# Gelu in groups of six tiles, candidate sums first, ten early zero matmuls, and layernorm scaling by ScalarE out of the bank

## The diff under test

Four things are altered. Down projection and Gelu go over six tiles at a time (`DOWNS`, 8 of them) in place of three (17). GpSimd's `sums` get their positions before all its other steps, one position earlier. `FILLED` is 10: each of the first ten attention units has one matmul of zeros, 256 columns, ahead of its transposes. And from front 2 on ScalarE no longer copies the centred tile for GpSimd to multiply: GpSimd makes only `rstd` (`front_rstd`), and ScalarE writes the scaled tile straight out of the bank (`front_xn`), with the later steps of a front one position later.

```diff
--- before.py
+++ after.py
@@ -32,15 +32,18 @@
 SET_OF = {t: g for g, tiles in enumerate(SETS) for t in tiles}
 LATE = [list(range(t, t + 3)) for t in range(0, NT - 4, 3)] + [[NT - 4, NT - 3], [NT - 2], [NT - 1]]
 LATE_OF = {t: k for k, tiles in enumerate(LATE) for t in tiles}
+DOWNS = [list(range(t, min(t + 6, NT))) for t in range(0, NT, 6)]
+DOWN_OF = {t: d for d, tiles in enumerate(DOWNS) for t in tiles}
 TS, NS = 3, 6
 XS, XSETS = 2, 6
-XRING, HRING, GRING = 4, 4, 5
+XRING, HRING, GSLOTS = 4, 4, 24
 DVE_FRONT, DVE_COPY, DVE_NORM, DVE_TAIL, DVE_PT = 2, 3, 3, 1, 5
-EARLY_FRONTS, FOLD, FILLED = 2, 0, 0
-
-
-TOK, CENTER, XNT, K, Q, V = range(6)
-FRONT = (0, 1, 4, 5, 5, 6)
+EARLY_FRONTS, FOLD, FILLED = 2, 0, 10
+
+
+TOK, CENTER, XNT, K, Q, V, XN = range(7)
+FRONT = (0, 1, 5, 6, 6, 7, 3)
+SCALED = 2
 CTXT, H2, CENTER2, XN2T, SIM = range(5)
 TAIL_AT = {0: (10, 11, 12, 14, (15, 16)), 1: (10, 11, 12, 14, (15, 16)), 2: (10, 11, 12, 14, (15, 17, 19, 21)),
            3: (11, 12, 13, 15, (17, 19, 21, 23))}
@@ -131,13 +134,13 @@
         at[pos] = (what, i)
         return pos
 
-    wish = [(2 * slot_after("first", t, 5) + (4 if t < 2 else 6), "sums", t) for t in range(NT)]
+    wish = [(2 * slot_after("first", t, 5) + (4 if t < 2 else 5), "sums", t) for t in range(NT)]
     for k, tiles in enumerate(LATE[:-2]):
         j = slot_after("second", tiles[-1], 5)
         after = 2 * j + 10 if k < len(LATE) - 3 else 2 * slot_after("first", NT - 1, 5) + 7
         wish += [(2 * j + 9, "den", k), (after, "select", k), (2 * j + 16, "weights", k), (2 * j + 17, "weigh", k)]
     pos = {}
-    for at_least, what, i in sorted(wish):
+    for at_least, what, i in sorted(wish, key=lambda w: (w[1] != "sums", w)):
         pos[what, i] = take(what, i, at_least)
     return at, pos
 
@@ -160,9 +163,10 @@
 
     wish = []
     for k, tiles in enumerate(LATE):
-        wish.append((max(tail_pos(SET_OF[tiles[-1]], XN2T) + 1, 46), 0, "down", k))
         if k < len(LATE) - 2:
             wish.append((POOL_POS["weigh", k] + 2, 1, "uT", k))
+    for d, tiles in enumerate(DOWNS):
+        wish.append((tail_pos(SET_OF[tiles[-1]], XN2T) + 1, 0, "down", d))
     for at_least, _, what, k in sorted(wish):
         at[take(at_least)] = (what, k)
         if what == "uT":
@@ -300,7 +304,7 @@
         lsum4 = sb("lsum4", [128, 4, NC])
         lsum2 = sb("lsum2", [128, 2, NC])
         lsum1 = sb("lsum1", [128, NC])
-        gel = sb("gel", [128, TS * GRING, NC])
+        gel = sb("gel", [128, GSLOTS, NC])
         u = sb("u", [128, NS, 128])
         uT = sb("uT", [128, TS, 128])
         out_sb = [sb(f"out_sb{i}", [128, TS, DM]) for i in range(2)]
@@ -382,7 +386,7 @@
             return slice(tiles[0] % NS, tiles[-1] % NS + 1)
 
         def gslots(k):
-            return slice(TS * (k % GRING), TS * (k % GRING) + len(LATE[k]))
+            return slice(LATE[k][0] % GSLOTS, LATE[k][-1] % GSLOTS + 1)
 
         def xslot(t):
             return XS * (SET_OF[t] % XSETS) + t - SETS[SET_OF[t]][0]
@@ -576,10 +580,10 @@
                     last = tr(W1[:, i * 128:(i + 1) * 128], xn2[:, i, :], ident[:])
                 last.then_inc(xn2T_ps, 1)
 
-            def down(k):
-                if k == 0:
+            def down(d):
+                if d == 0:
                     pe.wait_ge(ffn_loaded, 48)
-                for i, t in enumerate(LATE[k]):
+                for i, t in enumerate(DOWNS[d]):
                     last = mm(W1[:, i * NC:(i + 1) * NC], xn2T[:, xslot(t), :], w_down[:], start=True, stop=True)
                 last.then_inc(down_ps, 1)
 
@@ -698,7 +702,7 @@
                             late_out(k)
                 if FOLD <= j < FOLD + 4:
                     fold_keys(j - FOLD)
-            pe.wait_ge(gel_ready, len(LATE))
+            pe.wait_ge(gel_ready, len(DOWNS))
             pe.wait_ge(out_ready, len(LATE) - 2)
             late_uT(len(LATE) - 2)
             late_out(len(LATE) - 2)
@@ -722,8 +726,17 @@
                     last = run(junk[0:NP, 0, b, :], TB(g)[0:NP, b * DM:(b + 1) * DM], ACT.Square,
                                accum_out=ss[:, b:b + 1])
                 last.then_inc(ss_ready, 1)
+                if g >= SCALED:
+                    return
                 wait(act, xn_ready, g)
                 run(hc[:, 0:n], TB(g)[0:NP, 0:n * DM].rearrange("p (b d) -> p b d", b=n), ACT.Copy).then_inc(hc_ready, 1)
+
+            def front_xn(g):
+                act.wait_ge(ln1, 2 * g + 2)
+                act.wait_ge(xnT_ps, g)
+                for b in range(NB):
+                    last = run(xn[:, b, :], TB(g)[0:NP, b * DM:(b + 1) * DM], ACT.Copy, scale=rstd[:, b:b + 1])
+                last.then_inc(xn_ready, 1)
 
             def front_xnT(g):
                 act.wait_ge(xnT_ps, g + 1)
@@ -802,15 +815,15 @@
                 act.wait_ge(xn2T_ps, g + 1)
                 if g >= XSETS:
                     act.wait_ge(sim_ps, 2 * SETS[g - XSETS][-1] + 2)
-                    act.wait_ge(down_ps, LATE_OF[SETS[g - XSETS][-1]] + 1)
+                    act.wait_ge(down_ps, DOWN_OF[SETS[g - XSETS][-1]] + 1)
                 run(xn2T[:, xslot(SETS[g][0]):xslot(SETS[g][-1]) + 1], W1[:, 0:n * 128].rearrange("p (t d) -> p t d", t=n),
                     ACT.Copy).then_inc(xn2T_ready, 1)
 
-            def gelu(k):
-                n = len(LATE[k])
-                act.wait_ge(down_ps, k + 1)
-                wait(act, u_ready, k + 1 - GRING)
-                run(gel[:, gslots(k)], W1[:, 0:n * NC].rearrange("p (t c) -> p t c", t=n),
+            def gelu(d):
+                n, at = len(DOWNS[d]), DOWNS[d][0] % GSLOTS
+                act.wait_ge(down_ps, d + 1)
+                wait(act, u_ready, late_end(DOWNS[d][-1] - GSLOTS))
+                run(gel[:, at:at + n], W1[:, 0:n * NC].rearrange("p (t c) -> p t c", t=n),
                     ACT.Gelu).then_inc(gel_ready, 1)
 
             def copy_sim(t, k):
@@ -865,10 +878,10 @@
                         g = tail_at(pos - 1, part)
                         if g is not None and (g >= DVE_TAIL or part == CENTER2):
                             run_part(g)
-                    for part, run_part in ((TOK, front_hT), (CENTER, front_hc), (XNT, front_xnT),
+                    for part, run_part in ((TOK, front_hT), (CENTER, front_hc), (XN, front_xn), (XNT, front_xnT),
                                            (K, front_k), (Q, front_q), (V, front_v)):
                         f = front_at(pos - 1, part)
-                        if f and (part in (CENTER, Q) or f >= (DVE_FRONT if part == K else DVE_COPY)):
+                        if f and (part in (CENTER, XN, Q) or f >= (DVE_FRONT if part == K else DVE_COPY)):
                             run_part(f)
                     if pos % 8 == 1 and DVE_NORM <= pos // 8 - 1 < GROUPS:
                         copy_ctx(pos // 8 - 1)
@@ -990,7 +1003,7 @@
                 dve.wait_ge(last_chain, 7)
                 tt(lsum1[:], lsum2[:, 0], lsum2[:, 1], ALU.add).then_inc(last_chain, 1)
                 dve.wait_ge(last_chain, 8)
-                dve.wait_ge(gel_ready, k + 1)
+                dve.wait_ge(gel_ready, DOWN_OF[t] + 1)
                 wait(dve, uT_ps, late_end((t - NS)))
                 tt(u[:, at:at + 1, 0:NC], lsum1[:].unsqueeze(1), gel[:, gslots(k), :], ALU.mult).then_inc(last_u, 1)
 
@@ -1125,6 +1138,14 @@
                 tt(dst[:, 0:n], src[:, 0:n], r[:, 0:n].unsqueeze(2).to_broadcast([rows, n, DM]),
                    ALU.mult).then_inc(done, 1)
 
+            def front_rstd(g):
+                pool.wait_ge(ss_ready, g + 1)
+                pool.wait_ge(xn_ready, g)
+                own_wait(pool, pool_passed)
+                ts(var[:], ss[:], 1.0 / DM, EPS, ALU.mult, ALU.add).then_inc(ln1, 1)
+                pool.wait_ge(ln1, 2 * g + 1)
+                tt(rstd[:], var[:], power[0:NP], ALU.pow).then_inc(ln1, 1)
+
             def front_ln(g):
                 layernorm(ss_ready, hc_ready, ln1, xn_ready, g, ss, var, rstd, hc, xn, NB)
 
@@ -1206,7 +1227,7 @@
                 pool.wait_ge(wchain, base + 4)
                 tt(wsum1[:, 0:n], wsum2[:, 0:n, 0], wsum2[:, 0:n, 1], ALU.add).then_inc(wchain, 1)
                 pool.wait_ge(wchain, base + 5)
-                pool.wait_ge(gel_ready, k + 1)
+                pool.wait_ge(gel_ready, DOWN_OF[LATE[k][-1]] + 1)
                 wait(pool, uT_ps, late_end(LATE[k][-1] - NS))
                 own_wait(pool, pool_passed)
                 tt(u[:, at, 0:NC], wsum1[:, 0:n], gel[:, gslots(k), :], ALU.mult).then_inc(u_ready, 1)
@@ -1225,7 +1246,7 @@
                     tail_ln(g)
                 f = front_at(pos - 2, CENTER)
                 if f:
-                    front_ln(f)
+                    (front_rstd if f >= SCALED else front_ln)(f)
                 what, i = POOL_AT.get(pos, (None, None))
                 if what == "sums":
                     sums(i)
```

## The computation

```python
def reference(x, tokW, tokb, Wq, bq, Wk, bk, Wv, bv, Wo, bo, W_q, keys, down_embed, up_embed):
    # x: (64, 750, 32); patches of 16 steps, stride 8: 92 per sequence; d = 128
    h = einsum('bpf,df->bpd', patches(x), tokW) + tokb             # (64, 92, 128)
    n = (h - mean(h)) / sqrt(var(h) + 1e-5)                       # layernorm
    Q, K, V = heads(n @ Wq + bq), heads(n @ Wk + bk), heads(n @ Wv + bv)     # 8 heads of 16
    h = h + merge(softmax(Q @ K.T / 4) @ V) @ Wo + bo
    n = layernorm(h)
    q = (n @ W_q).reshape(b, 92, 2, 8, 64)
    sim = einsum('pbnhd,hkpd->pbnhk', q, keys)                    # 2 x 8 heads x 64 keys
    sx, sy = top_k(sim[0], 16), top_k(sim[1], 16)
    scores, idx = top_k(all 256 sums sx + sy, 16)
    g = softmax(scores) * gelu(n . down_embed[idx])
    return h + g @ up_embed[idx]
```

## Baseline

| | before |
|---|---|
| median of 3 runs | 686.05 us (685.88 to 694.49) |
| profiled execution, its own time | 687.5 us |
| its span | 685.6 us |
| mean granted TensorE clock | 0.863 |
| VectorE busy | 614.5 us (90%) |
| TensorE busy | 558.2 us (81%) |
| ScalarE busy | 440.0 us (64%) |
| GpSimd busy | 420.1 us (61%) |

### Profiler output for the unedited kernel

How to read it: one execution, slowest core, us unless ns; L and a number is a source line. 1 busy time by engine, 2 the same in 40 slices (tenths; PEclk the granted TensorE clock), 3 DMA queues, 4 the chain that set the end, 5 groups by cost and what they waited for, 6 DMA issues and landing times. The chain is left out here.

```text
span 685.6 us, 17009 instructions
## 1 busy us (share of the span) xinstructions
PE 558.2 (81%) x3380; PEld 422.6 (62%) x3380; DVE 614.5 (90%) x5378; ACT 440.0 (64%) x1438; POOL 420.1 (61%) x997
## 2 busy tenths in 40 slices
PE   8999896987889989787889788878978989676323
PEld 5787675764667767655668666656766766543212
DVE  3436899688999999989899997999999999999995
ACT  3247776774776877857676676766757678556311
POOL 2013433565677778587575758766847597668485
PEclk9689998899997999999997999998998899765555
DMA  6000010000100101000010101000010000000000
GB/s 143 1 18 19 21 30 15 6 22 14 30 18 19 29 19 30 19 18 14 17 30 20 29 19 30 6 18 25 20 29 18 12 14 19 1 1 13 12 3 27
DMA packets 23396, 14.54 MB, mean 21 GB/s; under 512 B 12682, under 2 KB 22972, under 8 KB 23228
## 3 DMA queue, kind: packets, MB, share of 16 engines
q1 hardware_dynamic: 23148, 13.19, 7.7%
q10 hardware_dynamic: 144, 0.26, 0.2%
HBM read 7.59 MB, written 3.01 MB: 15 GB/s over the span
## 5 line engine op out<-in xcount | busy, mean ns | idle before, releaser
L767 ACT ACTIVATE probs<-ps,negm 92x92 f32<-92x92 f32 x512 | 128.9, 337 | 60.0 <-DVE negm L945 59.7
L913 DVE MATCH_REPLACE8 sims<-best,sims 128x64 f32<-128x64 f32 x736 | 144.1, 221 | 0.0
L1153 POOL TENSOR_TENSOR cand<-less 128x32 f32<-128x32 f32 (+5 forms) x506 | 124.3, 284 | 9.5 <-POOL less L1140 7.0
L592 PE MATMUL ps<-w_sim,xn2T 128*128 128x512 f32 x184 | 110.6, 687 | 2.4 <-ACT sims L820 1.6
L504 PE MATMUL ps<-kT,qT 128*92 128x368 f32 x256 | 111.3, 519 | 0.7 <-DMA kT<-k_all 0.6
L528 PE MATMUL ps<-vx,probsT 92*92 92x17 f32 x1024 | 104.6, 236 | 0.0
L528 PEld LDWEIGHTS ps<-vx,probsT 92*92 92x92 f32 x1024 | 102.7, 174 | 0.0
L911 DVE MAX8 best<-sims 128x8 f32<-128x64 f32 x736 | 99.0, 221 | 0.4 <-ACT sims L820 0.3
L916 DVE MAX8 best<-sims 128x8 f32<-128x64 f32 x736 | 98.7, 223 | 0.0
L1120 POOL TENSOR_SCALAR var<-ss 128x1 f32<-128x1 f32 (+2 forms) x64 | 12.2, 191 | 138.3 <-ACT junk L722 98.3
L945 DVE TENSOR_REDUCE negm<-ps 92x4 f32<-92x368 f32 x128 | 68.3, 536 | 25.9 <-PE ps L504 25.9
(11 more groups left out here) (125 smaller groups left out, 1220.9 us busy)
## 6 DMA issues: line engine op xcount, KB each, us to landing
xT<-x_dram SPq DMA_DIRECT2D x32, 186.0 KB, 2.6
kT<-k_all SPq DMA_DIRECT2D x240, 11.5 KB, 1.8
out_dram<-out_sb SPq DMA_DIRECT2D x14, 192.0 KB, 2.1
sims<-qkpack_dram SPq DMA_DIRECT2D x1, 768.0 KB
w_tok<-wpack_dram ACTq DMA_DIRECT2D x1, 256.0 KB, 3.4
w_att<-wpack_dram SPq DMA_DIRECT2D x1, 256.0 KB, 5.8
out_dram<-out_sb SPq DMA_DIRECT2D x1, 128.0 KB, 1.8
out_dram<-out_sb SPq DMA_DIRECT2D x2, 64.0 KB, 1.6
```

Of the source, the lines that this page charges most:

```text
L592: mm(FB[:], xn2T[:, xslot(t), :], w_sim[:, k * HALF:(k + 1) * HALF], start=True, stop=True).then_inc(sim_ps, 1)
L767: last = run(probs[j % 2][:, i, :], S[j % 3][0:NP, i * NP:(i + 1) * NP], ACT.Exp, bias=negm[:, j % 8, i:i + 1])
L913: last = dve.match_replace(out=src, in_to_replace=best[:, at, p, h, 0:8], in_values=src, imm_value=TAKEN)
L1153: last = tt(dst, sx, sy, ALU.add)
```

## Forecast, written ahead of the run

VectorE was taken to bound the kernel, with gain only from its 71 us idle. Sums 12, zero matmuls 3 and Gelu 2 make 17, less about 3 for returning waits: 14 us, so 672 us, range 663 to 683.

## On the chip

New time over old: 0.967, so faster.

| | before | after |
|---|---|---|
| median | 686.2 us (4 runs, 685.88 to 694.49) | 665.4 us (4 runs, 664.75 to 666.52) |
| ratio of the means | | 0.967, 95% interval 0.960 to 0.974 |
| span of the profiled execution | 685.6 us | 664.7 us |
| VectorE busy | 614.5 us | 613.8 us |
| VectorE idle (span less busy) | 71.1 us | 50.9 us |

A forecast was written before the change was run, and what follows sets the result against it.

The forecast's parts named there:

- its 71 us of idle time: VectorE, busy 614.5 of 685.6 us: a gain can come only from the 71 us in which it is idle.
- the sums' term: VectorE's waits on GpSimd's candidate sums: 12 of 17.4 us expected back from earlier places and 30 multiplies gone from GpSimd.
- waits that would return in another place: Deduction from the summed gains of 17 us: about 3 us for waits that come back as others.
- The zero matmuls: Opening, TensorE: half clock costs some 8 us; ten matmuls cost 7 us if none hides; 3 us net gain expected.
- Gelu by sixes: ScalarE: 8 Gelus for 17 save 23 us of table loads; perhaps 2 us of kernel time through earlier scores.
- Scaling out of the bank: ScalarE, fronts: drops the 0.37 us copy, adds two activations; some 5 us more ScalarE time over 30 fronts.
- The other side: Zero matmuls add 7 us without lifting the clock, ScalarE awaits rstd, sums return only 3 us: 692 us; slower by over 2%: 0.04.

## Afterwards

### Why the direction was right and the gain larger than forecast

The forecast was 672 us with a range of 663 to 683; 665.4 us was measured. It was right about what bounds the kernel and on which wait the gain would fall, and much too low on the size of that term.

**What bounds it: right.** The forecast said that VectorE bounds the kernel and that a gain could come only out of its 71 us of idle time. In every kernel of this study VectorE is busy 613.7 to 614.5 us, and the span is that plus its idle time. The profiled executions, in us:

| kernel | span | VectorE idle | on candidate sums | on score matmuls | other |
|---|---|---|---|---|---|
| before | 685.6 | 71.1 | 17.4 | 25.9 | 27.8 |
| all four parts | 664.7 | 50.9 | 3.7 | 20.4 | 26.8 |
| sums placed as before | 683.2 | 68.8 | 22.8 | 19.2 | 26.8 |
| sums' positions alone | 668.9 | 55.2 | 3.2 | 25.4 | 26.6 |
| sums first, not earlier | 670.2 | 56.2 | 12.2 | 16.9 | 27.1 |
| no zero matmuls | 669.1 | 55.4 | 3.4 | 23.8 | 28.2 |
| scaling on GpSimd | 662.3 | 48.6 | 3.4 | 17.2 | 28.0 |
| Gelu by threes | 666.1 | 52.4 | 3.7 | 21.9 | 26.8 |

"Other" hardly moves; two waits make nearly all the difference.

**The main cause: the places of the candidate sums in GpSimd's fixed order.** The changed kernel with the sums put back took 684.6 us, as long as the kernel before within the measurement; the kernel before with only the sums moved took 671.7 us in place of 686.2. (The kernel before spreads, and by the interval of the ratio this is 9 to 21 us less.) Both halves of that part count: with the sums ahead of the other steps but not one position earlier the kernel took 671.4 us, so the order gives 13.2 of the 19.2 us (684.6 to 671.4) and the earlier position 6.0 (671.4 to 665.4; these kernels were timed in different series). The reason is seen at tile 5, in the kernel with the sums put back. What its sums need was there at 133.0 us. By the old rule GpSimd first waited 4.2 us for a front and then did the weights of earlier tiles, 2.20 + 1.47 + 0.82 us and smaller steps; the sums began at 147.6 us, and VectorE stood still for 5.6 us, although GpSimd is idle about 40% of the time.

**Not the clock.** The mean granted clock rose from 0.863 to 0.881 between the two profiled executions, but it does not carry the gain: with the sums put back, ten runs at clocks from 0.865 to 0.897 took 683.5 to 686.9 us, while the four of the changed kernel at 0.881 to 0.888 took 664.8 to 666.5 us.

**The step that failed: the size of the sums' term.** The forecast took 12 us back from the 17.4 us of waits and set off 3 us for waits that would return in another place, 9 us net. Measured, the term is 14.5 us on the kernel before and 19.2 us within the changed kernel. With the other three parts in place VectorE waited 22.8 us for the sums at their old positions and 3.7 us at the new ones: 19.1 us gone, of which the score waits behind the opening (from 60 us on) took back 1.3 us (from 6.0 to 7.3 us). On the kernel before 14.2 of the 17.4 us went; there the score waits behind the opening rose by 4.8 us (from 8.9 to 13.7 us), in an execution in which the clock fell to 0.50 for 20 us at about 100 us, so that what came back there stays open. The 12 us were too few from the start: only the wait of the first tile remains (3.2 us), whose sums stand at position 23 by both rules, while the sums of the other five waits all move three to five positions forward in the plan. Taken from the changed kernel one at a time, the four parts are worth 19.2 us (sums), 1.6 (zero matmuls), 2.5 (Gelu) and -1.5 (scaling), in all 21.8 us, near the 20.8 us measured; what the forecast lacked lies in the first.

**The zero matmuls: right mechanism, but not in every execution.** The forecast priced the half clock of the opening at some 8 us and expected 3 us net of the matmuls' own time. The 8 us are right for an execution in which the clock falls. The kernel before and the kernel with only the sums' positions moved run the same steps up to the first top-k block; it began at 55.3 us in the one, where the clock was 0.50 (the lower of TensorE's two levels, 1.2 in place of 2.4 GHz) from about 23 to 40 us, and at 47.5 us in the other, where it stayed at 1.00. Their stretches (length, PE, PEld, DVE, ACT, POOL, clock), the kernel before first:

```profile
20.00:23.00 3.00, 1.77 (x17) 1.65 (x17) 2.29 (x6) 0.00 (x0) 0.00 (x0) 1.00 0.00 0
24.00:40.00 16.00, 16.00 (x66) 13.19 (x66) 4.59 (x9) 2.69 (x13) 1.49 (x3) 0.50 0.00 0
```

```profile
20.00:23.00 3.00, 1.77 (x17) 1.52 (x17) 2.41 (x6) 0.00 (x0) 0.00 (x0) 1.00 0.02 5
24.00:40.00 16.00, 15.95 (x128) 13.93 (x128) 7.54 (x17) 7.38 (x34) 2.14 (x5) 1.00 0.03 7
```

TensorE was busy for the same 1.77 of 3.00 us in both, and then the clock fell in the one and not in the other. What the forecast had wrong is that it took the fall as given: without the matmuls the changed kernel's median is only 1.6 us higher. With them the clock stayed at 1.00 from 20 to 44 us in all five traces, and the first top-k block of the changed kernel began at 50.0 us. The runs without them lie further apart: 8.2 us (changed kernel without them, 4 runs), 5.5 us (only the sums' positions moved, 4 runs), 19.6 us (kernel before, 14 runs), against 0.7 to 3.4 us in the five kernels with them (4 to 10 runs each). The Trainium skill, "TensorE: Matmul & The Clock Gate", Part 1, says that the lower level is the default and activity lifts it, at a point that varies from run to run. No run here shows that rise, since the clock was at 1.00 from the start of each trace to about 20 us; what varies here is a fall behind it.

**Gelu by sixes: right.** The forecast was 23 us less of ScalarE's time and 2 us of the kernel's for it; with Gelu by threes ScalarE was busy 22.7 us longer and the kernel took 667.9 us, 2.5 us more, with runs that do not overlap.

**Scaling out of the bank: no gain, and dearer than forecast.** The forecast counted the multiplies gone from GpSimd towards the 12 us and gave the part no gain of its own. It costs ScalarE 7.1 us (forecast: some 5) and saves GpSimd 17.4 us. With the scaling back on GpSimd the kernel took 663.9 us, 1.5 us less, with runs that just overlap, and a wait on the sums of 3.4 us against 3.7. GpSimd's load was not what made the sums late.

**What adds up and what does not.** Over the sums alone the other three parts together bring 6.3 us (671.7 to 665.4); taken away one at a time they bring 2.5, 1.6 and -1.5, 2.6 in all. With the sums in their old places they bring 1.6 us, which is not to be told from zero (ratio 0.999, 0.995 to 1.003), for there what they save is waited away at the sums: that wait is 22.8 us in place of 17.4. The 3.7 us between 6.3 and 2.6 stay open; they are no larger than the spread of the runs without zero matmuls, and the kernels compared here were partly timed in different series.

**The other side did not come.** The strongest case for a slower kernel had the zero matmuls fail to lift the clock, ScalarE waiting for GpSimd's scale factor, and only 3 us of the sums' waits gone. In the trace after, the opening's clock is 1.00, the wait for the scale factor is 1.1 us in all, three times, and 13.7 us of the sums' waits are gone.

### What to carry to other kernels

Where engines run fixed lists, ask of each wait of the bounding engine which steps stand ahead of the awaited one on the releasing engine, and who needs them when; an engine idle 40% of the time can still be late by its order. Give the steps that the bounding engine waits for the first choice of slots, and price the move at the full sum of the waits at those places, then look for what returns elsewhere (here 1.3 of 19.1 us where it could be told). Savings elsewhere may show in the time only after that: here 1.6 us before the reordering, within the noise, and 6.3 us after it.

### What the runs showed of the hardware

Without the zero matmuls the opening's clock is a matter of chance between executions: of three traces it fell to 0.50 from about 23 us in two and stayed at 1.00 in one, and one of the two and the third had the same TensorE work up to there. Ten small matmuls settled it in all five traces that have them. One of them in the trace after, with the transposes behind it (start us, us):

```profile
25.68 0.60 PE L601 MATMUL ps<-warm 128*128 128x256 f32 x2
26.12 0.48 PE L517 MATMUL ps<-ident,probs 92*92 92x92 f32 x4
```

Each took 0.60 us at full clock (two records together), and the next work began 0.44 us after its start, so all ten took 4 to 6 us of TensorE. Some of that showed: at the full clock the first top-k block began at 47.5 us without them (only the sums' positions moved) and at 49.8 us with them (scaling on GpSimd, Gelu by sixes), 2.3 us later, from one trace each.

A switch of ScalarE's table cost 1.28 us and no more in these traces. In the trace after, around one Gelu (start us, us):

```profile
114.84 0.61 ACT L833 ACTIVATE sims<-ps 128x512 f32<-128x512 f32 x1
115.47 1.28 ACT L826 ACT_TABLE_LOAD   x1
116.76 0.42 ACT L826 ACTIVATE gel<-ps 128x300 f32<-128x300 f32 x1
```

The Gelu starts as the load ends. The Trainium skill, "ScalarE: Activation LUTs", section "What ACT_TABLE_LOAD costs", gives 1283 ns for the load, which agrees, and 2.66 us for a switch with its drain, which does not: the load began 0.02 us after the activation ahead of it had ended, the idle time ahead of the 8 loads on this line is 0.1 us in all, and 18 loads more, with nine more Gelus, made ScalarE busy for only 22.7 us more.
